# An eight-core Strassen-Winograd residual layer: P4 moved behind P7, accumulators b and c alternating between pairs, C11's rank product moved behind P3

## The diff under test

For pairs 2 to 6 the order of products becomes that of the last pair: P5 stands where P4 stood, behind P6, and P4 where P5 stood, behind P7. Accumulators b and c change places from pair to pair: P1, P2 and P4 use c in even pairs and b in odd ones, P5 the other. C22, which now is complete before C21, is mixed first; P1 of the next pair waits for what P5 left (U4, C22, the rank part), P5 for what P4 left (C21, the rank sum). The rank product of C11 moves from behind the sixth product to behind P3, the seventh. The steps of ScalarE and VectorE are put in an order to fit: VectorE's split of b for the second sample goes to the end of the pair, ScalarE's copy of C11 too, and the rank columns of A are split in groups of three tables and one instead of two and two.

```diff
--- before.py
+++ after.py
@@ -45,10 +45,10 @@
 RANKED = 4
 LEFT = {"P1": "A11", "P2": "A12", "P3": "S4", "P4": "A22", "P5": "S1", "P6": "S2", "P7": "S3"}
 
-ACCUMULATOR = {"P6": "a", "P7": "a", "P3": "a", "P5": "b", "P1": "c", "P2": "c", "P4": "c"}
+
+ACCUMULATOR = {"P6": "aa", "P7": "aa", "P3": "aa", "P1": "cb", "P2": "cb", "P4": "cb", "P5": "bc"}
 WIDE = ["P6", "P7", "P3"]
-ORDER = ["P1", "P2", "P6", "P4", "P7", "P5", "P3"]
-LAST_ORDER = ["P1", "P2", "P6", "P5", "P7", "P4", "P3"]
+ORDER = ["P1", "P2", "P6", "P5", "P7", "P4", "P3"]
 
 
 
@@ -63,8 +63,7 @@
 D = len(DIRECT)
 PLAIN = len(DIRECT[0])
 FIRST_BLOCKS = ["C11", "C21", "C12", "C22"]
-U_BLOCKS = ["C11", "C21", "C22", "C12"]
-LAST_BLOCKS = ["C11", "C22", "C21", "C12"]
+U_BLOCKS = ["C11", "C22", "C21", "C12"]
 SAMPLE_OF = {"C11": 0, "C12": 0, "C21": 1, "C22": 1}
 HALF_OF = {"C11": 1, "C12": 0, "C21": 1, "C22": 0}
 
...
@@ -195,6 +194,9 @@
         def acc_data(n):
             return acc[n][:, :, QUAD:QUAD + PIECE]
 
+        def acc_of(p, g):
+            return ACCUMULATOR[p][(g - D) % 2]
+
         def by_piece(ap):
             return ap.rearrange("p (b c) -> p b c", b=2)
 
...
@@ -225,7 +227,8 @@
             return acc["ca"[s]][:, 0, SPARE:SPARE + P] if g else z_ps[:, s, 0:P]
 
 
-        MIXED_LAST = ["C12", "C22"]
+        def mixed_last(s, g):
+            return "C12" if s == 0 else "C21" if g >= D else "C22"
 
         def table(p):
 
@@ -243,7 +246,7 @@
         def quads(group, g):
             if g == 0:
                 return quad_columns(0, 4, 0)
-            return quad_columns(0, 2, 0) if group == 0 else quad_columns(2, 4, 2)
+            return quad_columns(0, 3, 0) if group == 0 else quad_columns(3, 4, 3)
 
         def first_quads(i):
             return quad_columns(i, i + 1, 2 + i)
...
@@ -628,7 +631,7 @@
             def split_b(s, g):
                 act.wait_ge(b_landed[s], 16 * (g + 1))
                 if g:
-                    act.wait_ge(z_done[MIXED_LAST[s]], g)
+                    act.wait_ge(z_done[mixed_last(s, g - 1)], g)
                 nc.scalar.activation(b_now[:, s, :], b_raw[:, s, 0:O], ACT.Copy, scale=b_raw[:, s, O:O + 1]).then_inc(b_hi_ready[s], 1)
 
             def split_r(s, g):
...
@@ -748,9 +751,9 @@
                 split_left(n + 1)
                 split_u("C11", g)
                 split_r(0, g)
+                copy_z("C22", g - 1)
                 if g > D:
                     copy_z("C21", g - 1)
-                copy_z("C22", g - 1)
 
             def pair(g):
                 n = base(g) + AHEAD
@@ -758,20 +761,20 @@
                 split_left(n + 2)
                 split_left(n + 3)
                 split_b(0, g)
-                split_quads(0, g + 1)
                 if g > D:
                     copy_z("C12", g - 1)
+                split_quads(0, g + 1)
                 split_left(n + 4)
                 fill_stack(0, g)
-                split_u("C21", g)
+                split_u("C22", g)
                 split_left(n + 5)
                 split_g(g + 1)
                 split_b(1, g)
                 split_r(1, g)
-                split_u("C22", g)
-                copy_z("C11", g)
+                split_u("C21", g)
                 split_left(n + 6)
                 split_quads(1, g + 1)
+                copy_z("C11", g)
 
             def last_pair(g):
                 n = base(g) + AHEAD
...
@@ -894,24 +897,21 @@
                   .then_inc(b_lo_ready[s], 1)
 
             def save_r_part(g):
-
-                p, n = ("P4", "c") if g < PAIRS - 1 else ("P5", "b")
-                dve.wait_ge(product_done[p], turn(g))
+                dve.wait_ge(product_done["P5"], turn(g))
                 if g > D:
                     dve.wait_ge(r_summed, turn(g - 1))
-                nc.vector.tensor_copy(r_sum[:, 0, :], acc_rank(n)).then_inc(r_part_saved, 1)
+                nc.vector.tensor_copy(r_sum[:, 0, :], acc_rank(acc_of("P5", g))).then_inc(r_part_saved, 1)
 
             def sum_r(g):
-                p, n = ("P5", "b") if g < PAIRS - 1 else ("P4", "c")
-                dve.wait_ge(product_done[p], turn(g))
+                dve.wait_ge(product_done["P4"], turn(g))
                 dve.wait_ge(r_part_saved, turn(g))
                 dve.wait_ge(r_lo_ready[1], g)
-                nc.vector.tensor_tensor(r_sum[:, 1, :], acc_rank(n), r_sum[:, 0, :], ALU.add).then_inc(r_summed, 1)
+                nc.vector.tensor_tensor(r_sum[:, 1, :], acc_rank(acc_of("P4", g)), r_sum[:, 0, :], ALU.add).then_inc(r_summed, 1)
 
             def split_r(s, g):
                 dve.wait_ge(r_hi_ready[s], g + 1)
                 if s == 0:
-                    source = acc_rank("c" if g else "b")
+                    source = acc_rank(acc_of("P2", g) if g >= D else DIRECT_ACCUMULATOR[g]["C11"])
                 else:
                     source = r_sum[:, 1, :] if g >= D else acc_rank(DIRECT_ACCUMULATOR[g]["C21"])
                 nc.vector.tensor_tensor(r_lo[:, :, :], source.unsqueeze(1).to_broadcast([P, COPIES, QUAD]), r_hi[:, :, :],
@@ -1043,24 +1043,24 @@
                 split_left(n + 2)
                 sum_chain("U2", g)
                 split_left(n + 3)
+                save_r_part(g)
                 split_b(0, g)
-                save_r_part(g)
+                sum_chain("U4", g)
+                sum_chain("U3", g)
+                sum_chain("C22", g)
                 split_quads(0, g + 1)
-                sum_chain("U3", g)
-                sum_chain("C21", g)
+                fill_stack(0, g)
                 split_left(n + 4)
-                fill_stack(0, g)
-                split_u("C21", g)
+                split_u("C22", g)
                 split_left(n + 5)
                 split_g(g + 1)
-                split_b(1, g)
                 sum_r(g)
-                sum_chain("C22", g)
+                sum_chain("C21", g)
                 split_r(1, g)
-                split_u("C22", g)
-                sum_chain("U4", g)
+                split_u("C21", g)
                 split_left(n + 6)
                 split_quads(1, g + 1)
+                split_b(1, g)
 
             def last_pair(g):
                 n = base(g) + AHEAD
@@ -1238,13 +1238,14 @@
                 pe.wait_ge(left_hi_ready[p], lefts(p, g))
                 pe.wait_ge(left_lo_ready[p], lefts(p, g))
                 if i < RANKED:
-                    pe.wait_ge(quad_hi_ready[i // 2], turn(g) if i // 2 else g + 1)
-                    pe.wait_ge(quad_lo_ready[i // 2], turn(g) if i // 2 else g + 1)
+                    pe.wait_ge(quad_hi_ready[i // 3], turn(g) if i // 3 else g + 1)
+                    pe.wait_ge(quad_lo_ready[i // 3], turn(g) if i // 3 else g + 1)
 
                 if p == "P1":
                     if g > D:
 
-                        pe.wait_ge(c_summed["C21"], turn(g - 1))
+                        pe.wait_ge(u4_ready, turn(g - 1))
+                        pe.wait_ge(c_summed["C22"], turn(g - 1))
                         pe.wait_ge(r_part_saved, turn(g - 1))
                     else:
 
@@ -1271,10 +1272,10 @@
                 if p == "P5":
                     if g > D:
 
-                        pe.wait_ge(u4_ready, turn(g - 1))
-                        pe.wait_ge(c_summed["C22"], turn(g - 1))
+                        pe.wait_ge(c_summed["C21"], turn(g - 1))
                         pe.wait_ge(r_summed, turn(g - 1))
                     else:
+
                         pe.wait_ge(u_lo_ready["C22"], g)
                 if p == "P3":
                     pe.wait_ge(u3_ready, turn(g))
...
@@ -1393,11 +1394,11 @@
                 product("P1", g)
                 if g > D:
                     mix_r(1, g - 1)
+                    mix_u("C22", g - 1)
+                    product("P2", g)
+                    add_rank("C22", g - 1)
                     mix_u("C21", g - 1)
-                    product("P2", g)
                     add_rank("C21", g - 1)
-                    mix_u("C22", g - 1)
-                    add_rank("C22", g - 1)
                 else:
                     mix_u("C12", g - 1)
                     add_rank("C12", g - 1)
@@ -1413,14 +1414,14 @@
 
             def pair(g):
                 pair_start(g)
-                product("P4", g)
+                product("P5", g)
                 mix_c12(g - 1)
                 product("P7", g)
                 mix_r(0, g)
                 mix_u("C11", g)
-                product("P5", g)
+                product("P4", g)
+                product("P3", g)
                 add_rank("C11", g)
-                product("P3", g)
 
             def last_pair(g):
                 pair_start(g)
...
```

(42 more changed lines are left out.)

## The computation

```python
# x: (128 samples, 128 channels, 1024), float32
w = weights[subjects]                                # a 128x128 matrix for each sample, 8 subjects
x = x + einsum('bct,bcd->bdt', x, w)                 # layer 0 with its residual
H = einsum('btd,od->bto', x, W)                      # W: 1024 x 1024
xa = einsum('btd,brd->btr', x, A[adapter_idx])       # rank 16, 8 adapters
delta = einsum('btr,bor->bto', xa, Bm[adapter_idx]) * scalings[adapter_idx]
out = x + (H + delta)
```

## Baseline

| what | before |
|---|---|
| median time (3 runs) | 226.87 us (226.56 to 230.11) |
| profiled execution, its time and span | 227.5 us, span 225.0 us (slowest of 8 cores, 219.5 to 225.0) |
| TensorE matmul busy (PE) | 213.7 us, 95% |
| TensorE weight loads (PEld) | 191.5 us, 85% |
| VectorE (DVE) | 163.0 us, 72% |
| ScalarE (ACT) | 113.6 us, 50% |
| GpSimd (POOL) | 110.8 us, 49% |
| share of TensorE in the chain that ended last | 78% |

### One profiled run, no edit

The page is one execution under the profiler, slowest core; times in us unless marked ns, Lnnn a source line. Parts: engine busy times, 40 slices in busy tenths (PEclk is TensorE's granted clock), DMA queues, the critical chain, the costliest instruction groups (busy, mean ns, idle before and its releaser), DMA issues.

```text
span 225.0 us, 4077 instructions; the slowest of 8 cores (219.5 to 225.0 us)
## 1 busy us (share of the span) xinstructions
PE 213.7 (95%) x1322; PEld 191.5 (85%) x1322; DVE 163.0 (72%) x252; ACT 113.6 (50%) x214; POOL 110.8 (49%) x100
## 2 busy tenths in 40 slices
PE   7798996999999999999999999999999997999994
PEld 7698884899788899989899888989899886989883
DVE  2456969899899376884698459883799359883672
ACT  4356668364646554263447354462646544460632
POOL 2627863318927809546843782558554545700000
PEclk9999997999999999999999999999999999999999
DMA  6999922574011670078406741279107750242113
GB/s 131 282 266 320 323 81 68 159 245 119 26 44 47 215 301 1 10 185 260 159 0 182 194 186 47 70 166 320 55 1 200 193 211 9 66 167 96 47 47 140
DMA packets 14579, 31.74 MB, mean 141 GB/s; under 512 B 2144, under 2 KB 2400, under 8 KB 14560
## 3 DMA queue, kind: packets, MB, share of 16 engines
q1 hardware_dynamic: 11088, 20.98, 29.2%
q0 software_dynamic: 3328, 10.50, 16.1%
q10 hardware_dynamic: 144, 0.02, 0.1%
HBM read 23.09 MB, written 8.39 MB: 140 GB/s over the span
## 4 chain that ended last, share of the span: by engine, by line
PE 78%; DMA 6%; issue 5%; DVE 5%; ACT 2%; POOL 1%; SPq 1%; DVEq 0%; ACTq 0%
PE acc_c L1144 26%; PE acc_a L1125 21%; PE z_ps L1320 9%; PE acc_b L1144 6%; PE acc_b L1125 6%; DMA m_raw<-wt 4%; PE z_ps L1348 3%; PE acc_c L1125 3%; DMA ids<-tokens 2%; DVE chain L858 2%; PE acc_a L1144 1%; PE acc_a L1304 1%; ACT b_now L632 1%; DVE m_quad L877 1%; POOL a_raw L431 1%
## 5 line engine op out<-in xcount | busy, mean ns | idle before, releaser
L893 DVE SCALAR_TENSOR_TENSOR b_now<-b_raw,b_now 64x1024 fp32r<-64x1024 f32 x16 | 27.4, 1713 | 11.7 <-ACT b_now L632 11.4
L1144 PE MATMUL acc_c<-m_quad,left_hi 128*128 128x256 f32 (+1 forms) x168 | 34.8, 289 | 0.1
L1144 PE MATMUL acc_c<-m_quad,left_lo 128*128 128x256 f32 (+1 forms) x168 | 34.3, 286 | 0.0
L1144 PE MATMUL acc_c<-m_lo,left_hi 128*128 128x256 f32 x168 | 33.7, 282 | 0.0
L431 POOL DMA_INDIRECT a_raw<-a_rows,rows x16 | 20.5, 1282 | 20.8 <-DVE m_quad L877 14.5
L1125 PE MATMUL acc_a<-m_lo,left_hi 128*128 128x512 f32 x76 | 29.7, 391 | 0.0
L1144 PEld LDWEIGHTS acc_c<-m_quad,left_hi 128*128 128x128 f32 x168 | 27.0, 188 | 2.7 <-issue 1.2
L1125 PE MATMUL acc_a<-m_hi,left_hi 128*128 128x512 f32 x72 | 28.2, 392 | 0.0
L1125 PE MATMUL acc_a<-m_hi,left_lo 128*128 128x512 f32 x72 | 28.2, 391 | 0.0
L553 ACT CAST left_hi<-x_in 128x512 fp32r<-128x512 f32 x32 | 19.8, 621 | 15.9 <-PE acc_a L1125 6.0
L809 DVE TENSOR_TENSOR left_lo<-x_in,left_hi 128x512 fp32r<-128x512 f32 x32 | 24.9, 779 | 2.7 <-issue 1.4
(11 more groups left out here) (172 smaller groups left out, 480.2 us busy)
## 6 DMA issues: line engine op xcount, KB each, us to landing
x_in<-x SPq DMA_DIRECT2D x32, 256.0 KB
out<-z_out SPq DMA_DIRECT2D x27, 256.0 KB, 2.2
m_raw<-wt SPq DMA_DIRECT2D x8, 256.0 KB, 5.6
m_raw<-wt SPq DMA_DIRECT2D x4, 512.0 KB, 10.0
out<-s_sum SPq DMA_DIRECT2D x4, 256.0 KB, 3.8
a_raw<-a_rows,rows POOLq DMA_INDIRECT x16
g_raw<-w,rows POOLq DMA_INDIRECT x16
b_raw<-b_rows,rows POOLq DMA_INDIRECT x16
```

Of the source, the lines that this page charges most:

```text
L893: nc.vector.scalar_tensor_tensor(low, b_raw[P // 2:P, s, 0:O], b_raw[P // 2:P, s, O:O + 1], low, ALU.mult, ALU.subtract)\
L1144: done = mm(cols, part[:, n % LEFT_RING, k, :], rhs, start=starts and k == 0 and part is left_hi and side is hi, stop=k == KH - 1 and part ...
```

## Forecast, written ahead of the run

TensorE was taken to bound the kernel from about 65 us on, so only its standing time could change: 226.9 - 1.7 (rank product's waits) - 0.2 (unlisted releases) = 225.0 us, within 223.6 to 227.0 us.

## On the chip

Run time went down by 1.2%.

The changed kernel takes 223.78 us (median of 19 executions) where the kernel before, in as many, took 226.87 us. The ratio is 0.9876 with a 95% interval of 0.9845 to 0.9908, so about 2.8 us are gone (2.1 to 3.5 us). Executions in which one die ran disturbed are left out of every ratio here, but not of the two medians.

A forecast was written before the change was run, and what follows sets the result against it.

The forecast's parts named there:

- TensorE bounds these pairs: Pairs from about 65 us on: TensorE busy all 15.00 us from 165 to 180 us, so only its standing time can change.
- The step that failed: C11's rank product, L1348: twelve matmuls more slack, at least 1.8 us, exceed the longest wait of 1.4 us, saving 1.7 us.
- The split of b that the prediction read ahead of the late stack: On VectorE before the stack at 189.39 us: waited 2.31 us for ScalarE, took 2.17 us, making the stack late.
- The strongest way to the other side: VectorE late summing C12 behind P4: TensorE waits 0.69 us at each of five pair ends, 3.5 us more, giving 228.5 us.
- The estimate of 0.2 us: P4 waiting less closely for reads of P2's accumulator, and other releases too short to be listed: 0.2 us saved.

## Looking back

### Why the prediction was right in its time and wrong in its reason

The prediction said 225.0 us, 1.9 us less than before, since TensorE bounds these pairs and stood for 1.7 us waiting for the stack that C11's rank product needs. Measured were 223.78 us and a ratio of 0.9876 (0.9845 to 0.9908). That TensorE bounds these pairs held. That the time came out near the sum is in part luck: the change also moved a step that the sum had not counted as a gain.

**The main cause.** VectorE's split of b for the second sample stood in front of the rank sum, and ScalarE's list behind the rank sum ended in the copy of P1 that P2 waits for. On core 7 before, the split ran for 2.20 us from 114.69 us, the rank sum followed at 116.92 us, the copy of P1 at 119.47 us, and P2 began at 120.20 us after TensorE had stood 0.91 us. The change puts this split at the end of the pair, behind the rank sum. With the change, TensorE needs 128.8 to 128.9 us on every core from the first rank mixing of pair 2 to the second of pair 7 (the distance, below); before, it needed 131.6 us in the mean of the cores, 2.8 us more, which is the size of the whole gain. That the place of the split is necessary is shown twice: the kernel before with only C11's rank product behind P3 has a ratio of 1.0031 (1.0000 to 1.0063), and the new order of products and accumulators, with the split in front of the rank sum and the rank product in its old place, has 0.9991 (0.9941 to 1.0041). In both, P2 waits for the copy of P1 for some 15 us summed over the cores (15.5 and 14.7 us; 5.0 us before). The first of the two differs in the split alone from the kernel with both moves, whose ratio is 0.9803 (0.9719 to 0.9887).

**It is not sufficient alone.** The kernel before with only the split moved has a ratio of 0.9985 (0.9952 to 1.0018): TensorE then waits for the stack instead, 14.9 us over the cores, where it was 4.9 us. The rank product needs slack as well. Moving it behind P3 gives that: with both moves, and products and accumulators as before, the ratio is that 0.9803, and the distance 128.8 to 129.1 us. The exchange of P4 and P5 gives it too: the whole change with only the rank product put back in front of P3 has a distance of 128.9 to 129.3 us. So of the three things in the change's name, the exchange with its accumulators is not needed for the gain, and the part that is needed is not in the name.

**The step that failed.** "Behind P3 the rank product has one wide product more of slack ... So the change takes away 1.7 us" treats a listed wait as time to be had by removing it. Removing it alone gave nothing, because the copy of P1, a few microseconds later, was late too, and the wait of TensorE merely moved there. Only with both places relieved did TensorE run through. The split of b that the prediction read ahead of the late stack, 2.17 us long from 183.20 us on core 1, is moreover the first sample's, which the change does not take away; the second sample's, which it moves, stands behind the stack there (189.39 us):

```profile
191.69 2.20 DVE L893 SCALAR_TENSOR_TENSOR b_now<-b_raw,b_now 64x1024 fp32r<-64x1024 f32 x1
```

**The risk that was the cure.** The strongest way to the other side was that VectorE, with the split of b now behind P4, would come late to the sum of C12 and cost 3.5 us. It did not: no core of the changed kernel waits for that sum, the split takes 1.28 to 1.29 us in its new place, and its move is what worked. The price was looked for in what now stands behind the split, not in what had stood behind it before (the rank sum, and ScalarE's list).

**The size.** The 1.7 us were read on one core, the slowest. That core lost 131.7 - 128.8 = 2.9 us in these pairs, the mean core 2.8 us, and one 5.7 us. The waits that the lists name come to 11.4 us over the eight cores (4.9 for the stack, 5.0 for the copy of P1, 1.5 for the high part of the rank sum), 1.4 us a core and half of what was lost; core 0 lists none of them and lost 0.9 us. A listed idle time also understates its cost: the wait of 1.40 us for the stack made the rank product start 1.6 us later than the step of the matmuls ahead of it would have, and smaller delays are not listed at all, such as a P2 on the same core that began 1.00 us behind the start of the mixing in front of it, where the changed kernel has 0.75 us. The estimate of 0.2 us for these was too small.

What stays open: in the new order with the split in front of the rank sum, ScalarE's copy of C11 also stood earlier, so that run has two differences on the late list and not one. The whole change with nothing but the split put back in front of the rank sum was not run, so its necessity there is inferred from the two kernels above. When only the split of b is moved, the waits for the stack of over 1.1 us follow longer splits of the first sample beside GpSimd's sums (1.90 us or more), but waits of about 0.5 us stand behind splits of 1.28 us too, and those are not explained. With both moves and the old order, two cores of one chip had long waits of P4, 8.1 and 9.1 us, that another chip did not show; whether the exchange makes the kernel steadier there was not tried.

### What to carry to other kernels

A wait removed at one place shows its gain only if the next place on the same late engine has slack: look for what else ends behind the same steps, and try the move alone. In a fixed order of steps ask of each long one what stands behind it that another engine waits for; a step needed late should not stand in front of a short one needed early. On several cores, compare distances between equal marks on all of them, not one core's list of waits.

### What the runs showed of the hardware

The same split of b takes 1.28 us alone and more beside a GpSimd sum that began ahead of it or with it. In the kernel before it took 2.20 us when it started 0.20 us after a GpSimd sum of two SBUF operands (from 114.49 us, 1.32 us long, on core 7), and that sum is itself released by a VectorE step just ahead, so they met in pair after pair: on all eight cores the second split takes 2.19 to 2.21 us in each of pairs 2 to 6. At the end of the pair, where GpSimd has no sum, it takes 1.28 to 1.29 us on all of them. The Trainium skill, "SBUF — State Buffer", section "SBUF: two separate sides", states that VectorE and GpSimd share a pair of ports by an exclusive lock, so that a VectorE operation with two SBUF inputs waits for a GpSimd operation that reads SBUF and started first. The rows agree, with 2.20 - 1.28 = 0.92 us of waiting, 0.20 us less than the 1.12 us that the sum still had to run. The first sample's split, which the change leaves near GpSimd's sums, still takes up to 2.41 us in the changed kernel.

On core 4 of the kernel before, TensorE stood 1.50 and 0.87 us within 4 us, and its granted clock then fell. Windows of that core (us, busy time of PE, PEld, DVE, ACT, POOL, granted clock, DMA share, GB/s):

```profile
92.00:94.50 2.50, 1.00 (x7) 0.81 (x7) 1.91 (x5) 1.21 (x3) 1.57 (x1) 1.00 0.18 18
94.50:97.00 2.50, 1.63 (x7) 1.19 (x7) 2.50 (x5) 1.57 (x5) 0.00 (x0) 0.82 0.89 290
97.00:102.00 5.00, 5.00 (x29) 4.74 (x28) 2.54 (x7) 2.60 (x6) 3.88 (x4) 0.75 0.58 135
102.00:107.00 5.00, 5.00 (x33) 4.55 (x32) 2.91 (x5) 1.93 (x4) 1.32 (x2) 1.00 0.85 213
```

A mean of 0.75 lies between the levels of 1.2 and 2.4 GHz: a part of the window ran at the lower one. From its first matmul to the start of what follows it, the product P2 took 4.53 us (96.05 to 100.58 us), and the next narrow one 2.94 us (104.48 to 107.42 us), so the two waits cost 4.53 - 2.94 = 1.59 us more than they lasted.
